# Scaling three of the four probability quarters on ScalarE instead of two

## The chip, the cores and the metric

The program runs on one core of a Trainium2 chip. A core has TensorE (PE, matrix products and transposes into the PSUM banks), VectorE (DVE), ScalarE (ACT), GpSimd (POOL, which here also issues the indirect gathers) and SyncE (SP, which issues the plain DMAs). Each engine works through its own queue of instructions in the order in which they were written, and the queues meet only at semaphores. The metric is the device time of one execution in microseconds; smaller is better.

## The reference

128 sequences of 64 tokens with 128 features go through one decoder layer of three blocks, each followed by a residual sum and a layer norm:

```
x = layernorm(x + self_attention(x))                 # 16 heads of 8, causal
x = layernorm(x + cross_attention(ctx, x))           # 16 heads of 64, keys = ctx tokens and x tokens
x = layernorm(x + experts(x))                        # 8 heads pick 1 of 2048 experts each

# inside cross_attention, for every sequence and head:
sim  = (q * scale) @ k.T                             # 64 x 128
attn = softmax(where(mask, sim, -max))               # exp(sim - top) / sum
out  = (attn @ v) @ Wout, then a layer norm of its own
```

The change touches the division of the softmax in the cross attention: the exponentials are multiplied by one over their row sum.

## The kernel before, in words

Two sequences make a pair, so there are 64 pairs. After a short preparation the self attention runs over all pairs as a block of its own, and its output stays on chip in `X`. Then the block `cross_attention_and_experts` runs over all pairs as a software pipeline. In its step s every engine does work of several pairs: cross attention of pair s, the closing norm of pairs s-1 and s-2, routing and gathers of pair s-3, and the expert sums of pairs s-4 and s-5. Nothing is scheduled by a program: each engine has a function `step(s)` that lists its work in the order of its queue, and `steps` writes it out for every s.

The probabilities of a pair are made in four quarters u = 0 to 3 (sequence u % 2, eight heads each), every one 128 partitions by 512 elements. A quarter goes this way:

- TensorE, `scores(n, u)`, into bank 0 or 1; VectorE, `tops(n, u)`, the negated row maxima; ScalarE, `exps(n, u)`, four exponentials with their row sums into `xprobs0` or `xprobs1` (u % 2); VectorE, `invert(n, u)`, the reciprocals of the sums in `xinv`.
- The scaling by `xinv`. In the kernel before, quarters 0 and 2 are scaled on GpSimd (`scale` at line 1138, one tensor_tensor of 512 columns, semaphore `scaled_pool`), quarters 1 and 3 on ScalarE (`scale` at line 1011, four activations of 128 columns, semaphore `scaled_act`).
- TensorE, `turn(n, u)`, four transposes, which wait for the scaling; ScalarE, `turn_copy(n, u)`, to `xprobs_t`; TensorE, `values(n, u)`; ScalarE, `z_copy(n, u)`; and after four quarters TensorE, `output(n)`.

The folded queries of a pair are made in four parts c = 0 to 3 in one PSUM bank (bank 4): TensorE, `queries(n, c)`, waits until ScalarE, `q_copy(n, c-1)`, has emptied the bank. The same bank also takes the transposed inputs (`inputs_turn`, emptied by `inputs_copy`) and the output product (`output`, read by VectorE in `out_moments` and `out_gain`), which `inputs_turn` of the next step waits for through the semaphore `y_read`.

Further work that the prediction speaks of: `gelu` on ScalarE (lines 1036 to 1048), with a table load ahead of it and one behind it; `louts` on VectorE (line 1401), which waits for it; `gather` on GpSimd (line 1155), eight indirect DMAs of a pair, which wait for `index` from VectorE (line 1331); and `kv_scales` on GpSimd, queued behind the gathers, for which ScalarE's `kv_norm` waits.

Of the kernel before, what the change touches and what calls it, by code (L numbers as in the profile page):

```python
# [45 lines left out]
def wait(eng, sem, value):  # L46

    if value > 0:
        eng.wait_ge(sem, value)
# [585 lines left out]
def cross_attention_and_experts(nc, bank, ctx_in, X, gb, kv_gb, fold_a, fold_b, ident, identb, ones_row, key_mask, eps_t,  # L635
# [12 lines left out]
    with ExitStack() as stack:  # L648
# [3 lines left out]
        def sem(name):  # L652
            return stack.enter_context(nc.semaphore(name))
# [46 lines left out]
        scaled_pool = sem("scaled_pool")  # L700
        scaled_act = sem("scaled_act")
# [114 lines left out]
        def _(pe):  # L816
# [42 lines left out]
            def turn(n, u):  # L859
                if not n.real():  # L860
                    return
                pe.wait_ge(scaled_act if u % 2 else scaled_pool, 2 * n.t + u // 2 + 1)
                wait(pe, turned_copied, 4 * n.t + u)
                for i in range(4):
                    last = nc.tensor.transpose(turned_ps[:, i * P:(i + 1) * P], probs[u % 2][:, i, :], ident[:, :])  # L865
                last.then_inc(turned, 1)
# [82 lines left out]
        def _(act):  # L949
            def kv_norm(n):  # L950
                if not n.real():
                    return

                wait(act, kv_shift_done, n.t + 1)
                wait(act, kv_gained, n.t)
                for b in range(2):
                    nc.scalar.activation(kv_hat[:, b, :], kv_in[n.slot][:, b, :], ACT.Identity, bias=kv_shift[:, b:b + 1],
                                         scale=kv_rstd[:, b:b + 1]).then_inc(kv_hat_done, 1)

            def out_norm(n):  # L960
                if not n.real():
                    return
                wait(act, o_shift_done, n.t + 1)
                nc.scalar.activation(X[:, n.t, :], o_resid[:, :], ACT.Identity, bias=o_shift[:, 0:1],
                                     scale=o_rstd[:, 1:2]).then_inc(x_normed, 1)

            def result_norm(n):
                if not n.real():
                    return
                act.wait_ge(e_shift_done, n.t + 1)  # L970
                wait(act, stored[n.slot], 16 * n.turn)
                nc.scalar.activation(result[n.slot][:, :], e_resid[n.slot][:, :], ACT.Identity, bias=e_shift[:, 0:1],
                                     scale=e_rstd[:, 0:1]).then_inc(result_done, 1)
# [7 lines left out]
            def inputs_copy(s, n, r):  # L981
                if n.real() or r.real():
                    act.wait_ge(turned_in, s.t + 2)
                if n.real():
                    wait(act, scores_done, 4 * (n.t - 1))
                    nc.scalar.activation(kv_t[n.slot][:, :, :].rearrange("p b k -> p (b k)"), kv_turn_ps,  # L986
                                         ACT.Copy).then_inc(kv_copied, 1)
                if r.real():
                    wait(act, hid_done, r.t - 1)
                    nc.scalar.activation(x_t[r.slot][:, :], x_turn_ps, ACT.Copy).then_inc(x_t_copied, 1)  # L990

            def q_copy(n, c):
                if not n.real():
                    return
                act.wait_ge(q_done, 4 * n.t + c + 1)
                wait(act, scores_done, 4 * (n.t - 1))
                nc.scalar.activation(q_t[n.slot][:, :, 4 * c:4 * c + 4, :].rearrange("p b h q -> p h b q"),  # L997
                                     q_ps.rearrange("p (h b q) -> p h b q", h=4, b=2), ACT.Copy).then_inc(q_copied, 1)

            def exps(n, u):  # L1000
                if not n.real():
                    return
                act.wait_ge(top_done, 4 * n.t + u + 1)
                wait(act, turned, 4 * n.t + u - 1)
                wait(act, inv_done, 4 * n.t + u - 1)
                for i in range(4):
                    nc.scalar.activation(probs[u % 2][:, i, :], scores_ps[u % 2][:, i * P:(i + 1) * P], ACT.Exp,  # L1007
                                         bias=ntop[u % 2][:, i:i + 1],
                                         accum_out=total[u % 2][:, i:i + 1]).then_inc(exp_done, 1)

            def scale(n, u):
                if not n.real():
                    return
                act.wait_ge(inv_done, 4 * n.t + u + 1)
                for i in range(4):
                    last = nc.scalar.activation(probs[u % 2][:, i, :], probs[u % 2][:, i, :], ACT.Copy,  # L1016
                                                scale=inv[u % 2][:, i:i + 1])
                last.then_inc(scaled_act, 1)

            def turn_copy(n, u):  # L1020
                if not n.real():
                    return
                act.wait_ge(turned, 4 * n.t + u + 1)
                wait(act, z_done, 4 * n.t + u - 1)
                nc.scalar.activation(probs_t[u % 2][:, :], turned_ps, ACT.Copy).then_inc(turned_copied, 1)

            def z_copy(n, u):
                if not n.real():
                    return
                b, half = u % 2, u // 2  # L1030
                act.wait_ge(z_done, 4 * n.t + u + 1)
                wait(act, y_done, n.t - 1)
                nc.scalar.activation(z_t[n.slot][:, 8 * half:8 * half + 8, b, :],  # L1033
                                     z_ps.rearrange("p (h q) -> p h q", h=8), ACT.Copy).then_inc(z_copied, 1)
# [15 lines left out]
            def act_copy(n):  # L1050
                if not n.real():
                    return
                act.wait_ge(act_turned, n.t + 1)
                wait(act, out_done, n.t)
                nc.scalar.activation(act_t[:, :, :].rearrange("p c k -> p (c k)"), act_turn_ps,
                                     ACT.Copy).then_inc(act_copied, 1)

            def step(s):
                q_copy(s.at(1), 3)
                kv_norm(s.at(2))  # L1060
                z_copy(s, 3)
                exps(s.at(1), 1)
                result_norm(s.at(-5))
                out_norm(s.at(-1))
                turn_copy(s.at(1), 0)
                scale(s.at(1), 1)
                exps(s.at(1), 2)
                inputs_copy(s.at(1), s.at(2), s.at(-1))
                turn_copy(s.at(1), 1)
                z_copy(s.at(1), 0)  # L1070
                q_copy(s.at(2), 0)
                exps(s.at(1), 3)
                q_copy(s.at(2), 1)
                turn_copy(s.at(1), 2)
                gelu(s.at(-3))
                z_copy(s.at(1), 1)
                act_copy(s.at(-3))
                scale(s.at(1), 3)
                q_copy(s.at(2), 2)
                exps(s.at(2), 0)  # L1080
                z_copy(s.at(1), 2)
                turn_copy(s.at(1), 3)
# [3 lines left out]
        def _(pool):  # L1086
# [51 lines left out]
            def scale(n, u):  # L1138
                if not n.real():
                    return  # L1140
                pool.wait_ge(exp_done, 4 * (4 * n.t + u + 1))
                pool.wait_ge(inv_done, 4 * n.t + u + 1)
                nc.gpsimd.tensor_tensor(  # L1143
                    probs[u % 2][:, :, :], probs[u % 2][:, :, :],
                    inv[u % 2][:, :].rearrange("p (i k) -> p i k", k=1).broadcast_to([P, 4, P]),
                    ALU.mult).then_inc(scaled_pool, 1)
# [25 lines left out]
            def step(s):  # L1172
                scale(s, 0)
                result_scale(s.at(-6))
                out_scale(s.at(-2), 1)
                kv_affine(s.at(1))
                bias_x(s.at(-1))
                out_scale(s.at(-1), 0)
                scale(s, 2)
                gather(s.at(-3), (3, 4, 5))  # L1180
                gather(s.at(-3), (0, 1, 2))
                gather(s.at(-3), (6, 7))
                kv_scales(s.at(2))
# [3 lines left out]
        def _(dve):  # L1187
# [8 lines left out]
            def invert(n, u):  # L1196
                if not n.real():
                    return
                dve.wait_ge(exp_done, 4 * (4 * n.t + u + 1))
                wait(dve, scaled_act if u % 2 else scaled_pool, 2 * n.t + u // 2)  # L1200
                nc.vector.reciprocal(inv[u % 2][:, :], total[u % 2][:, :]).then_inc(inv_done, 1)  # L1201

            def kv_moments(n):
# [363 lines left out]
```

## Time and profile before

| what | value |
|---|---|
| median of 3 runs | 1806.74 us (1804.57 to 1809.47) |
| the profiled execution | 1806.86 us |
| its span in the profile | 1805.1 us |
| busy: PE, DVE, ACT, POOL | 94%, 93%, 85%, 70% |
| `exps` on ScalarE, L1007 ACTIVATE | 1024 of 361 ns |
| scaling on ScalarE, L1016 | 512 of 389 ns |
| scaling on GpSimd, L1143 | 128 of 1039 ns |
| indirect gathers on GpSimd, L1155 | 512 of 1027 ns |

The span runs from the first to the last instruction; 1.76 us lie around it. The cross attention and the experts take the span from about 345 us on. A row of a timeline gives the start, the duration, the engine, the line and what is written and read; in brackets stands how long the engine was idle before it and who ended that. Durations of neighbouring instructions on ScalarE and VectorE overlap, so what one of them takes of its queue is the distance between two starts, not its duration.

### The profile page before, as it was taken

The page shows a single profiled execution, that of the slowest core. Times are in us where ns is not written, and L with a number is a line of the kernel's source. Part 1 is how long each engine was busy: PE and PEld are TensorE (multiplying, and loading weights), DVE is VectorE, ACT ScalarE, POOL GpSimd, SP SyncE. Part 2 cuts the span into 40 slices and gives each one's busy share as a digit, 9 for nine tenths or more (in the row PEclk, how much of TensorE's full clock was granted, in tenths as well). Part 3 has the DMA queues.
Part 4 walks back from the last instruction along what each step waited for, and adds up shares of the span by engine and source line. Part 5 has one row for each costly group of instructions (what it writes and reads, how often), then busy time and mean ns, then how long its engine had stood idle before and what let it go on. Part 6 is the DMA issues. An engine that isn't in the chain of part 4 may idle for free.

```text
span 1805.1 us, 49416 instructions
## 1 busy us (share of the span) xinstructions
PE 1690.8 (94%) x13738; PEld 1302.6 (72%) x13738; DVE 1671.6 (93%) x7268; ACT 1534.7 (85%) x4806; POOL 1256.3 (70%) x2011
## 2 busy tenths in 40 slices
PE   4999999599999999999999999999999999999961
PEld 3677777477777777777777777777777777777730
DVE  4999999337999999999999999999999999999997
ACT  1888888388999999999999999999999999999932
POOL 3677777436777777777777777777777777777662
PEclk8999999799999999999999999999999999999975
DMA  4222222001111111111111111111111111111010
GB/s 117 55 65 62 61 62 63 21 8 28 26 28 31 28 25 26 40 33 32 28 33 33 35 32 32 30 32 33 32 30 32 35 32 29 30 35 27 22 24 17
DMA packets 131555, 65.07 MB, mean 36 GB/s; under 512 B 75392, under 2 KB 122880, under 8 KB 131284
## 3 DMA queue, kind: packets, MB, share of 16 engines
q1 hardware_dynamic: 90324, 34.13, 7.4%
q0 software_dynamic: 40960, 27.78, 6.2%
q8 instruction: 115, 1.88, 0.4%
q14 instruction: 156, 1.28, 0.2%
HBM read 227.03 MB, written 4.19 MB: 128 GB/s over the span
## 4 chain that ended last, share of the span: by engine, by line
PE 57%; DVE 12%; issue 5%; ACT 5%; SPq 1%; DMA 1%; POOL 1%; DVEq 0%; ACTq 0%; POOLq 0%
PE bank L839 11%; PE bank L891 9%; PE bank L873 9%; PE bank L855 9%; PE bank L882 9%; PE bank L865 5%; DVE prod L1401 2%; DVE bank L1390 2%; DVE key_y L1312 1%; PE bank L917 1%; DVE bank L1434 1%; PE bank L850 1%; PE bank L822 1%; PE bank L900 1%; ACT xprobs L1007 1%
## 5 line engine op out<-in xcount | busy, mean ns | idle before, releaser
L1155 POOL DMA_INDIRECT rows<-in_table,index x512 | 525.9, 1027 | 205.2 <-issue 138.9
L1007 ACT ACTIVATE xprobs<-bank,ntop 128x128 f32<-128x128 f32 x1024 | 357.0, 361 | 0.0
L855 PEld LDWEIGHTS bank<-kv_t,xq_t 128*128 128x128 f32 x2048 | 250.5, 193 | 61.6 <-issue 60.6
L839 PEld LDWEIGHTS bank<-kv_t,fold_a 128*128 128x128 f32 x2048 | 251.3, 194 | 41.7 <-ACT kv_t L986 39.7
L891 PE MATMUL bank<-fold_g,ex_t 128*128 128x512 f32 x512 | 269.4, 608 | 10.4 <-DVE row_hit L1276 5.6
L839 PE MATMUL bank<-kv_t,fold_a 128*128 128x128 f32 x2048 | 277.0, 279 | 1.8 <-ACT xq_t L997 1.3
L855 PE MATMUL bank<-kv_t,xq_t 128*128 128x128 f32 x2048 | 272.1, 276 | 0.0
L873 PE MATMUL bank<-xprobs_t,kv 128*128 128x512 f32 x512 | 264.6, 599 | 0.0
L1390 DVE SCALAR_TENSOR_TENSOR bank<-rows,lin_g,bank 128x256 f32<-128x256 f32 x512 | 246.1, 481 | 0.4
L882 PE MATMUL bank<-fold_b,z_t 128*128 128x128 f32 x2048 | 239.3, 275 | 0.7 <-ACT z_t L1033 0.7
L882 PEld LDWEIGHTS bank<-fold_b,z_t 128*128 128x128 f32 x2048 | 233.8, 192 | 1.5 <-ACT z_t L1033 1.5
L1007 ACT ACTIVATION_READ_ACCUMULATOR xprobs<-bank,ntop 128x1 f32 x1024 | 208.3, 203 | 0.0
L1401 DVE CUSTOM_DVE_ANT_0 prod<-act_h,rows 128x256 f32<-128x256 f32 x512 | 191.1, 420 | 2.2 <-ACT act_h L1044 0.2
L1193 DVE TENSOR_REDUCE ntop<-bank 128x4 f32<-128x512 f32 x256 | 173.7, 678 | 18.7 <-PE bank L855 18.6
L997 ACT ACTIVATE xq_t<-bank 128x512 f32<-128x512 f32 x256 | 149.6, 584 | 41.5 <-PE bank L839 41.5
L555 POOL TENSOR_TENSOR probs<-probs,inv 128x1024 f32<-128x1024 f32 x64 | 121.7, 1902 | 83.6 <-DVE inv L622 83.6
L1434 DVE SCALAR_TENSOR_TENSOR bank<-rows,lout_g,bank 128x128 f32<-128x128 f32 x512 | 176.1, 344 | 1.1
L865 PEld LDWEIGHTS bank<-ident,xprobs 128*128 128x128 f32 x1024 | 123.9, 141 | 67.2 <-issue 35.2
L1143 POOL TENSOR_TENSOR xprobs<-xprobs,xinv 128x512 f32<-128x512 f32 x128 | 133.0, 1039 | 54.4 <-DVE xinv L1201 47.7
L1016 ACT ACTIVATE xprobs<-xprobs,xinv 128x128 f32<-128x128 f32 x512 | 161.9, 389 | 0.0
L1033 ACT ACTIVATE z_t<-bank 128x512 f32<-128x512 f32 x256 | 150.6, 588 | 4.8 <-PE bank L873 4.7
L865 PE MATMUL bank<-ident,xprobs 128*128 128x128 f32 x1024 | 153.8, 273 | 0.4 <-ACT xprobs L1016 0.4
(161 smaller groups left out, 3795.0 us busy)
## 6 DMA issues: line engine op xcount, KB each, us to landing
x_t<-in_xT SPq DMA_DIRECT2D x128, 64.0 KB, 2.1
rows<-in_table,index POOLq DMA_INDIRECT x512, 2.8
xqk_t<-in_xT SPq DMA_DIRECT2D x64, 64.0 KB, 2.1
x_row<-in_x SPq DMA_DIRECT2D x64, 64.0 KB, 2.3
kv_in<-in_ctx SPq DMA_DIRECT2D x128, 32.0 KB, 2.1
kv_in<-X SPq DMA_DIRECT2D x128, 32.0 KB, 1.9
result<-result SPq DMA_DIRECT2D x64, 64.0 KB, 1.5
factors<-in_wq_t SPq DMA_DIRECT2D x1, 512.0 KB, 4.5
```

Of the source, the lines that this page charges most:

```text
L839: last = nc.tensor.matmul(q_ps[:, h * P:(h + 1) * P], fold_a[:, 4 * c + h, :], x_tokens, start=True, stop=True)
L855: last = nc.tensor.matmul(ps[:, i, :], q_t[n.slot][:, b, h:h + 2, :].rearrange("p h q -> p (h q)"), kv_t[n.slot][:, b, :], start=False, st ...
L865: last = nc.tensor.transpose(turned_ps[:, i * P:(i + 1) * P], probs[u % 2][:, i, :], ident[:, :])
L873: nc.tensor.matmul(z_ps, kv[n.slot][:, u % 2, :], probs_t[u % 2][:, :], start=True, stop=True).then_inc(z_done, 1)
L882: last = nc.tensor.matmul(y_ps, z_t[n.slot][:, h, :, :].rearrange("p b q -> p (b q)"), fold_b[:, h, :], start=(h == 0), stop=(h == HEADS - 1))
L891: nc.tensor.matmul(sims_ps, x_t[n.slot][:, :], fold_g[:, 4 * c:4 * c + 4, :].rearrange("p h k -> p (h k)"), start=True, stop=True).then_in ...
L1007: nc.scalar.activation(probs[u % 2][:, i, :], scores_ps[u % 2][:, i * P:(i + 1) * P], ACT.Exp, bias=ntop[u % 2][:, i:i + 1], accum_out=tot ...
L1155: nc.gpsimd.indirect_dma_start(out=rows[n.slot][:, h, :], out_offset=None, in_=table, in_offset=bass.IndirectOffsetOnAxis(ap=index[n.slot] ...
L1193: nc.vector.tensor_reduce(ntop[u % 2][:, :], scores_ps[u % 2].rearrange("p (i k) -> p i k", i=4), AX_X, ALU.max, negate=True).then_inc(top ...
L1390: nc.vector.scalar_tensor_tensor(hid_ps[:, 0:FFN], weights, lin_g[:, h:h + 1], hid_ps[:, 0:FFN], ALU.mult, ALU.add).then_inc(hidden_step, 1)
L1401: nc.vector.tensor_tensor_reduce(prod[:, h, :], act_h[:, :], rows[n.slot][:, h, A_OUT:A_OUT + FFN], 1.0, 0.0, ALU.mult, ALU.add, lout[:, h ...
L1434: nc.vector.scalar_tensor_tensor(e_resid[n.slot][:, :] if h == FH else out_ps[:, 0:DIM], weights, lout_g[:, h:h + 1], out_ps[:, 0:DIM], AL ...
```

## The change

Quarter 2 is scaled on ScalarE too. Its call goes out of GpSimd's `step` and into ScalarE's, between `z_copy` of quarter 0 and the `q_copy` of the next pair's first part. The semaphores are counted anew: `scaled_act` now rises three times a pair, `scaled_pool` once.

```
--- before.py
+++ after.py
@@ -859,7 +859,7 @@
             def turn(n, u):
                 if not n.real():
                     return
-                pe.wait_ge(scaled_act if u % 2 else scaled_pool, 2 * n.t + u // 2 + 1)
+                pe.wait_ge(scaled_act if u else scaled_pool, 3 * n.t + u if u else n.t + 1)
                 wait(pe, turned_copied, 4 * n.t + u)
@@ -1068,6 +1068,7 @@
                 inputs_copy(s.at(1), s.at(2), s.at(-1))
                 turn_copy(s.at(1), 1)
                 z_copy(s.at(1), 0)
+                scale(s.at(1), 2)
                 q_copy(s.at(2), 0)
                 exps(s.at(1), 3)
                 q_copy(s.at(2), 1)
@@ -1176,7 +1177,6 @@
                 kv_affine(s.at(1))
                 bias_x(s.at(-1))
                 out_scale(s.at(-1), 0)
-                scale(s, 2)
                 gather(s.at(-3), (3, 4, 5))
@@ -1197,7 +1197,7 @@
                 dve.wait_ge(exp_done, 4 * (4 * n.t + u + 1))
-                wait(dve, scaled_act if u % 2 else scaled_pool, 2 * n.t + u // 2)
+                wait(dve, scaled_pool if u == 2 else scaled_act, n.t + 1 if u == 2 else 3 * n.t + (-1, 0, 0, 1)[u])
                 nc.vector.reciprocal(inv[u % 2][:, :], total[u % 2][:, :]).then_inc(inv_done, 1)
```

ScalarE's queue in the middle of the program, from the copy of the transposed inputs (`kv_t`) to the copy of quarter 2's transposes (`xprobs_t`), before:

```order
L986 ACTIVATE kv_t<-bank 128x256
L990 ACTIVATE ex_t<-bank 128x128
L1025 ACTIVATE xprobs_t<-bank 128x512
L1033 ACTIVATE z_t<-bank 128x8x64
L997 ACTIVATE xq_t<-bank 128x4x2x64
L1007 ACTIVATE xprobs,xtotal<-bank,ntop 128x128 x4
L997 ACTIVATE xq_t<-bank 128x4x2x64
L1025 ACTIVATE xprobs_t<-bank 128x512
```

And the same place with the change (`xq_t` is what `q_copy` writes, `z_t` what `z_copy` writes):

```order
L986 ACTIVATE kv_t<-bank 128x256
L990 ACTIVATE ex_t<-bank 128x128
L1025 ACTIVATE xprobs_t<-bank 128x512
L1033 ACTIVATE z_t<-bank 128x8x64
L1016 ACTIVATE xprobs<-xprobs,xinv 128x128 x4
L997 ACTIVATE xq_t<-bank 128x4x2x64
L1007 ACTIVATE xprobs,xtotal<-bank,ntop 128x128 x4
L997 ACTIVATE xq_t<-bank 128x4x2x64
L1025 ACTIVATE xprobs_t<-bank 128x512
```

Four activations of line 1016 have come in ahead of the first copy of the queries; the rest of the queue stands as it was.

GpSimd's queue in the middle of the program, from the bias of the norm (`x_bias`) over the gathers (`rows`) to the next pair's `kv_scales`, before:

```order
L1136 TENSOR_TENSOR x_bias<-X,gb 128x128
L1122 TENSOR_TENSOR o_eps<-o_mv,eps_t 128x1
L1125 TENSOR_TENSOR o_rstd<-o_eps,mhalf 128x1
L1143 TENSOR_TENSOR xprobs<-xprobs,xinv 128x512
L1155 DMA rows<-in_table,index 128x768 x8
L1094 TENSOR_TENSOR kv_eps<-kv_mv,eps_t 128x2
```

And with the change, where every line number of this engine is higher by one:

```order
L1137 TENSOR_TENSOR x_bias<-X,gb 128x128
L1123 TENSOR_TENSOR o_eps<-o_mv,eps_t 128x1
L1126 TENSOR_TENSOR o_rstd<-o_eps,mhalf 128x1
L1156 DMA rows<-in_table,index 128x768 x8
L1095 TENSOR_TENSOR kv_eps<-kv_mv,eps_t 128x2
```

One tensor_tensor has gone from ahead of the eight gathers. TensorE's and VectorE's queues hold the same work in the same order; only the semaphore that `turn` of quarter 2 and the `invert` calls wait for is another.

## Rows read from the trace of the kernel before

**Rows 1.** The page's part on the chain that ended last, shares by engine.
```profile
PE 57%; DVE 12%; issue 5%; ACT 5%; SPq 1%; DMA 1%; POOL 1%; DVEq 0%; ACTq 0%; POOLq 0%
```

**Rows 2.** Windows: length, busy us of PE, PEld, DVE, ACT, POOL, clock, DMA.
```profile
600.00:1700.00 1100.00, 1096.68 (x7289) 857.94 (x7287) 1092.82 (x5398) 1016.00 (x3311) 818.08 (x1276) 1.00 0.12 31
```

**Rows 3.** Waits from 600 to 1700 us: total, times, longest.
```profile
ACT kv_t L986 <- PE bank L826: 45.1, 51, 1.1
ACT xq_t L997 <- PE bank L839: 24.6, 102, 0.3
```

**Rows 4.** Timeline of ScalarE, a step in the middle: start, duration, instruction, idle before.
```profile
1005.87 0.36 ACT L1044 ACTIVATE act_h<-bank 128x256 f32<-128x256 f32 x1
...
1020.86 0.38 ACT L986 ACTIVATE kv_t<-bank 128x256 f32<-128x256 f32 x1 [0.73 <-PE bank L826]
...
1021.29 0.60 ACT L1025 ACTIVATE xprobs_t<-bank 128x512 f32<-128x512 f32 x1
1021.77 0.62 ACT L1033 ACTIVATE z_t<-bank 128x512 f32<-128x512 f32 x1
1022.67 0.60 ACT L997 ACTIVATE xq_t<-bank 128x512 f32<-128x512 f32 x1 [0.29 <-PE bank L839]
1023.17 0.36 ACT L1007 ACTIVATE xprobs<-bank,ntop 128x128 f32<-128x128 f32 x1
...
1023.51 0.37 ACT L1007 ACTIVATE xprobs<-bank,ntop 128x128 f32<-128x128 f32 x1
...
1024.86 0.60 ACT L997 ACTIVATE xq_t<-bank 128x512 f32<-128x512 f32 x1 [0.20 <-PE bank L839]
...
1027.37 0.36 ACT L1044 ACTIVATE act_h<-bank 128x256 f32<-128x256 f32 x1
```

**Rows 5.** Timeline of ScalarE, scaling of quarter 3 and its successor.
```profile
1008.71 1.26 ACT L1016 ACTIVATE xprobs<-xprobs,xinv 128x128 f32<-128x128 f32 x4
1009.88 0.57 ACT L997 ACTIVATE xq_t<-bank 128x512 f32<-128x512 f32 x1
```

**Rows 6.** Timeline of VectorE around the same step.
```profile
1019.80 0.35 DVE L1234 SCALAR_TENSOR_TENSOR o_row<-bank,o_mv,gb 128x128 f32<-128x128 f32 x1
1020.07 0.48 DVE L1390 SCALAR_TENSOR_TENSOR bank<-rows,lin_g,bank 128x256 f32<-128x256 f32 x1
...
1021.07 0.47 DVE L1390 SCALAR_TENSOR_TENSOR bank<-rows,lin_g,bank 128x256 f32<-128x256 f32 x1
...
1027.76 0.42 DVE L1401 CUSTOM_DVE_ANT_0 prod<-act_h,rows 128x256 f32<-128x256 f32 x1
```

**Rows 7.** Timeline of TensorE: inputs_turn, turn of quarter 2, second queries.
```profile
1020.30 0.41 PE L822 MATMUL bank<-ident,kv 128*128 128x128 f32 x2
...
1023.33 0.60 PE L865 MATMUL bank<-ident,xprobs 128*128 128x128 f32 x4
1023.77 1.06 PE L839 MATMUL bank<-kv_t,fold_a 128*128 128x128 f32 x8
```

**Rows 8.** Timeline of ScalarE: gelu at both ends of 58 steps, and of one step.
```profile
444.61 0.36 ACT L1044 ACTIVATE act_h<-bank 128x256 f32<-128x256 f32 x1
...
595.38 0.36 ACT L1044 ACTIVATE act_h<-bank 128x256 f32<-128x256 f32 x1
...
617.44 0.36 ACT L1044 ACTIVATE act_h<-bank 128x256 f32<-128x256 f32 x1
...
1696.96 0.36 ACT L1044 ACTIVATE act_h<-bank 128x256 f32<-128x256 f32 x1
```

**Rows 9.** Timeline of GpSimd: scaling of quarter 2, then the first gather.
```profile
1020.77 1.04 POOL L1143 TENSOR_TENSOR xprobs<-xprobs,xinv 128x512 f32<-128x512 f32 x1
1022.63 1.15 POOL L1155 DMA_INDIRECT rows<-in_table,index  x1 [0.82 <-DVE index L1331]
```

**Rows 10.** Timeline of ScalarE in the second step, while the pipeline fills.
```profile
364.31 0.60 ACT L997 ACTIVATE xq_t<-bank 128x512 f32<-128x512 f32 x1 [0.28 <-PE bank L839]
...
366.22 0.60 ACT L997 ACTIVATE xq_t<-bank 128x512 f32<-128x512 f32 x1
```

More of the change, by code:

```diff
@@ L861, in turn @@
                     return
-                pe.wait_ge(scaled_act if u % 2 else scaled_pool, 2 * n.t + u // 2 + 1)
+                pe.wait_ge(scaled_act if u else scaled_pool, 3 * n.t + u if u else n.t + 1)
                 wait(pe, turned_copied, 4 * n.t + u)
@@ L1070, in step @@
                 z_copy(s.at(1), 0)
+                scale(s.at(1), 2)
                 q_copy(s.at(2), 0)
@@ L1178, in step @@
                 out_scale(s.at(-1), 0)
-                scale(s, 2)
                 gather(s.at(-3), (3, 4, 5))
@@ L1199, in invert @@
                 dve.wait_ge(exp_done, 4 * (4 * n.t + u + 1))
-                wait(dve, scaled_act if u % 2 else scaled_pool, 2 * n.t + u // 2)
+                wait(dve, scaled_pool if u == 2 else scaled_act, n.t + 1 if u == 2 else 3 * n.t + (-1, 0, 0, 1)[u])
                 nc.vector.reciprocal(inv[u % 2][:, :], total[u % 2][:, :]).then_inc(inv_done, 1)
```

## The prediction

> **What bounds the kernel now.** I read the chain of waits first, then the busy time of a steady stretch, then the waits in it, then the timelines of one step. The chain by engine gives TensorE 57% of the span and ScalarE only 5% [rows 1], and from 600 to 1700 us TensorE is busy 1096.7 of 1100 us, VectorE 1092.8, ScalarE 1016.0 and GpSimd 818.1 [rows 2]. That looks like a kernel bound by TensorE, in which ScalarE has 7.6% to spare. Per step it is less clear. One step is the distance between two gelus on ScalarE, 1027.37 - 1005.87 = 21.50 us [rows 4]. TensorE and VectorE are both almost full, so what matters is where the queues hand over to each other. Following a step backwards from the gelu gives a ring:
>
> - gelu starts at 1005.87 and ends at 1006.23. VectorE's expert products (line 1401) need it; a step later gelu ends at 1027.73 and the first product starts at 1027.76 [rows 4, 6]. VectorE waits there.
> - VectorE then works without a break worth naming (7.2 us idle in 1100 [rows 2]) until it has read the output product: line 1234 ends at 1019.80 + 0.35 = 1020.15. TensorE's `inputs_turn` may overwrite that bank only then and starts at 1020.30 [rows 6, 7].
> - ScalarE's copy of the transposed inputs waited 0.73 us for those transposes and starts at 1020.86. From there ScalarE takes 1027.37 - 1020.86 = 6.51 us to the next gelu, with two short waits for TensorE on the way, both ahead of a `q_copy` (0.29 and 0.20 us) [rows 4].
>
> So although ScalarE idles more than TensorE, 6.51 us of every step are ScalarE's stretch of a closed ring, and the change puts its four activations into just that stretch. What they cost is what the two waits can't swallow.
>
> **The change part by part.**
>
> *Four activations more on ScalarE, between z_copy and q_copy.* The same four for quarter 3 start at 1008.71 and their successor starts at 1009.88: they take 1.17 us of the queue, and the last ends 1.26 us after the first start [rows 5]. The reciprocals that they need are old by then: GpSimd starts the same quarter's scaling at 1020.77 [rows 9], and the new place is reached at 1021.77 plus one distance of such a copy, 1021.77 - 1021.29 = 0.48 [rows 4], which is 1022.25. So there is no wait ahead of them. Now the stretch, step by step:
>
> - `q_copy` of part 0 starts at 1022.25 + 1.17 = 1023.42 instead of 1022.67: 0.75 later. The queue stood still there for 1022.67 - 1022.25 = 0.42 us (the wait of 0.29 is what shows of it behind the copy's end), and that much is swallowed.
> - The four exponentials of quarter 3 follow as closely as before. One takes 1023.51 - 1023.17 = 0.34 us of the queue, four take 1.36, so ScalarE was free at 1024.53 and stood until 1024.86, 0.33 us [rows 4]. Now it is free at 1024.53 + 0.75 = 1025.28.
> - Whether the next `q_copy` can start then hangs on TensorE. `turn` of quarter 2 (1023.33 before) needs the last scaling, which ends at 1022.25 + 1.26 = 1023.51; with the 0.15 us that `inputs_turn` needed after its release, that is 1023.66. The second `queries` (1023.77 before) needs the late `q_copy`, which ends at 1023.42 + 0.60 = 1024.02; with the same 0.15 it starts at 1024.17, 0.40 late, and ends at 1023.77 + 1.06 + 0.40 = 1025.23 [rows 4, 7]. That is just ahead of 1025.28, so ScalarE sets the start: 1025.28 instead of 1024.86, 0.42 us late.
> - Behind that the queue was gapless up to gelu, so gelu comes 0.42 us later, VectorE's products with it, and the next `inputs_turn` too. The step grows from 21.50 to 21.92 us.
>
> Queued behind the new activations are all of ScalarE's work and, through it, TensorE, which loses about the same 0.40 us at `turn` and `queries`. These are one delay and not two: both engines are late together when the ring comes round. The gain cannot be taken from the 0.73 us at the inputs copy, since that wait ends with the ring and moves along with it.
>
> The shortest count of the cost is 1.17 less all that stood idle (0.42 + 0.33), 0.42; the bounds are 0, if the ring had room that I do not see, and the whole 1.17. I take 0.42. Over the 58 steps between the gelus at 444.61 and 1696.96 [rows 8] that is +24.4 us.
>
> *What the longer step absorbs.* 58 steps took 1696.96 - 444.61 = 1252.35 us; 58 times 21.50 is 1247.0. So 5.35 us come from single steps that are longer, such as 617.44 - 595.38 = 22.06 [rows 8]. They come, as I read it, from late gathers, since GpSimd's `kv_scales` and VectorE's work on the gathered rows stand behind them. The gathers start from VectorE's `index`, which lies ahead of the delayed gelu, while what uses them lies behind it. So they gain 0.42 us of room, and the worst excess (22.06 - 21.50 = 0.56) shrinks to 0.14. I take 1.0 us as left, that is -4.3; bounds 0 and -5.35.
>
> *The tensor_tensor less on GpSimd.* It took 1.04 us, and the first gather behind it started at 1022.63 after 0.82 us of idle time that VectorE's `index` ended [rows 9]. Taking it away makes the idle time longer and starts no gather sooner. Zero, and it can't be below unless something else gains from a quiet GpSimd. VectorE doesn't: the product sum of line 1390 takes 0.47 us at 1021.07, while GpSimd scales, and 0.48 us at 1020.07, ahead of it [rows 6, 9].
>
> The Trainium skill, "SBUF — State Buffer", section on who interferes with whom, has a rule that speaks for a gain here: GpSimd and VectorE share a port pair, and a VectorE instruction with two SBUF inputs is blocked for the whole of a GpSimd instruction that reads SBUF. By the row above nothing is gained, as line 1390 reads one of its inputs from PSUM; the rule and the row then give the same zero, and only a VectorE instruction with two SBUF inputs beside the removed operation would make the sum smaller.
>
> *The semaphores.* The same number of waits on each engine, on counts that are reached in time: `invert` of quarter 0 now waits for a scaling on ScalarE that stands in the queue ahead of the exponentials that it waits for anyway. Zero, and no gain either, since no wait is dropped.
>
> *The fill.* Pairs 0 to 4 are scaled before the first gelu, where steps are shorter. In the second step the two `q_copy` start 366.22 - 364.31 = 1.91 us apart [rows 10], against 2.19 in the middle [rows 4]: the second one does not wait, so the loss there is 0.75 and not 0.42. I take two steps of 0.75 and three of 0.42, +2.8 us; bounds 0 and 5 times 1.17, 5.9. For the last pair I take zero: no further queries follow it.
>
> *The sum.* 24.4 - 4.3 + 2.8 = +22.9 us on the profiled execution's 1806.86 us (span 1805.1 and 1.76 around it), so 1829.8, rounded to 1830. The median of the runs, 1806.74, is the same within 0.1 us. Its own range: each step's 0.42 is built from rows rounded to 0.01 us and from a release of 0.15 us borrowed from another place, say 0.35 to 0.50 (20 to 29 us), with the other terms between their values and bounds: 1821 to 1839.
>
> **The rivals.**
>
> *ScalarE has room (no change).* ScalarE waited 45.1 us in 51 steps for the inputs copy and 24.6 us for the two `q_copy` [rows 3], 1.37 us a step, more than the 1.17 added. If TensorE set the step alone and the 0.73 us wait could take the shift, the loss would be 0: 1806.9. Against it: VectorE starts its products 0.03 us after gelu's end, so a later gelu is felt at once [rows 4, 6].
>
> *The late steps go and nothing is paid (faster).* GpSimd's queue is 1.04 us shorter in each step. If its lateness, and not VectorE's index, set the gathers, and ScalarE's room took the activations, all the 5.35 us of longer steps would go: 1801.5. It decides only if the first gather of a step started from the queue rather than from a wait, and it did not [rows 9]. This is the side on which the skill's port rule would work, too.
>
> *The second idle time is not usable (slower still).* If TensorE's delay at `turn` and `queries` were larger than I reckon, the second `q_copy` would wait for TensorE again and all 0.75 us would reach gelu: 58 times 0.75 is 43.5, less 5.35, plus 5 times 0.75: 1848.8. TensorE's late start by 0.40 speaks against it; it would need a release of 0.5 us instead of 0.15.
>
> *Everything added is paid (the change's full price).* 58 + 5 times 1.17 less 5.35: +68.4, 1875.2. The idle times before both `q_copy` would have to reappear, for which nothing in the rows speaks.
>
> **How the numbers follow.** Forecast 1830 us: 0.82. No change: 0.06. Faster, 1801.5: 0.04. Slower still, 1849: 0.07; the full price: 0.01. This kernel's measurement can tell about 0.3%, 5.4 us, from no change; the forecast's range begins 14 us above the time before. So faster 0.04, same 0.06, slower 0.90. The range that should hold the time 8 times in 10 is the forecast's own with a little on both sides for the unseen bounds of the cover and the fill: 1818 to 1842.
>
> **What would show it.** In the changed kernel: the distance between gelus in the middle 21.9 us and almost constant, with hardly any step above 22.0; the idle time before both `q_copy` on ScalarE gone; `inputs copy` still waiting 0.7 to 1.1 us; TensorE with a new wait of 0.3 to 0.4 us before `turn` of quarter 2 and the second `queries`, for ScalarE; VectorE idle about 0.4 us a step before the first product of line 1401 or before the similarities just ahead of it; the first gather still released by `index`. I am wrong if gelus stay 21.5 us apart (the ring had room), if they are 22.2 apart (a wait stays before the second `q_copy`), or if VectorE's instructions get shorter with GpSimd quiet.

## The result, and the profile after

The changed kernel takes 1833.34 us (median of 4 runs, 1832.12 to 1834.48) against 1806.67 us for the kernel before, measured beside it. The ratio is 1.0146, with a 95% interval of 1.0134 to 1.0159: 26.7 us slower. The forecast was 1830 (1818 to 1842), 23 us slower.

The window of the steady stretch, line for line the one of [rows 2] (length, then busy us of PE, PEld, DVE, ACT, POOL):

```profile
600.00:1700.00 1100.00, 1094.96 (x7151) 839.11 (x7150) 1076.62 (x5303) 1046.08 (x3451) 768.61 (x1201) 1.00 0.12 31
```

ScalarE's busy time rose from 1016.0 to 1046.1 us and it still isn't full. VectorE, which was busy for 1092.8 us, now idles for 23 us. TensorE looks as full as before, since its records cover nearly all the time in both traces.

ScalarE's stretch from the inputs copy to gelu, the counterpart of [rows 4], and the gelus at both ends of the 58 steps and of one step, as in [rows 8] (start, duration, instruction, idle before):

```profile
447.97 0.36 ACT L1044 ACTIVATE act_h<-bank 128x256 f32<-128x256 f32 x1
...
1013.14 0.38 ACT L986 ACTIVATE kv_t<-bank 128x256 f32<-128x256 f32 x1 [0.69 <-PE bank L826]
...
1014.55 1.27 ACT L1016 ACTIVATE xprobs<-xprobs,xinv 128x128 f32<-128x128 f32 x4
1015.72 0.59 ACT L997 ACTIVATE xq_t<-bank 128x512 f32<-128x512 f32 x1
...
1017.62 0.60 ACT L997 ACTIVATE xq_t<-bank 128x512 f32<-128x512 f32 x1
1018.11 0.59 ACT L1025 ACTIVATE xprobs_t<-bank 128x512 f32<-128x512 f32 x1
1018.72 1.28 ACT L1040 ACT_TABLE_LOAD   x1
...
1020.12 0.36 ACT L1044 ACTIVATE act_h<-bank 128x256 f32<-128x256 f32 x1
...
1042.10 0.36 ACT L1044 ACTIVATE act_h<-bank 128x256 f32<-128x256 f32 x1
...
1723.98 0.36 ACT L1044 ACTIVATE act_h<-bank 128x256 f32<-128x256 f32 x1
```

The stretch takes 1020.12 - 1013.14 = 6.98 us instead of 6.51, and the step 1042.10 - 1020.12 = 21.98 instead of 21.50 (the median step is 21.97). Neither `q_copy` shows a wait any more, while the inputs copy waits as long as ever. The waits of the same stretch (who waited for whom: total, times, longest) show what became of them, and who idles now:

```profile
POOL rows L1156 <- DVE index L1331: 101.4, 50, 2.6
...
PEld bank L865 <- ACT xprobs L1016: 67.2, 100, 0.9
...
ACT kv_t L986 <- PE bank L826: 43.8, 50, 1.1
...
DVE best_x L1268 <- PE bank L891: 11.1, 43, 0.3
DVE prod L1401 <- ACT act_h L1044: 7.3, 45, 0.2
```

Against [rows 3] the lines `ACT xq_t L997 <- PE` are gone and `ACT kv_t` is the same (43.8 against 45.1 us). TensorE's weight loads wait for ScalarE's scalings for 67.2 us, in two quarters of a step. In the kernel before they did so in one quarter, for 21.0 us (the same view of it):

```profile
PEld bank L865 <- ACT xprobs L1016: 21.0, 50, 0.4
```

So 46 us of that wait are new, and they belong to quarter 2. VectorE waits 0.37 us a step (18.4 us in 50) for the similarities and for gelu, and GpSimd's first gather is still released by VectorE's index, after about 1 us more of idle time than in [rows 9].

### The profile page after: what moved, and what is told of

Read it like the earlier page. It is cut to its first block, busy times and chain, and to the rows that moved or that the text cites. A ratio compares the mean times of both kernels' runs of the same rounds, so it can differ in the third digit from the quotient of the medians.

```text
span 1832.7 us, 49544 instructions
## 1 busy us (share of the span) xinstructions
PE 1715.0 (94%) x13738; PEld 1300.1 (71%) x13738; DVE 1675.2 (91%) x7268; ACT 1597.6 (87%) x5062; POOL 1212.3 (66%) x1947
## 4 chain that ended last, share of the span: by engine, by line
PE 65%; ACT 9%; issue 3%; DVE 3%; POOL 1%; DMA 0%; SPq 0%; ACTq 0%; DVEq 0%; POOLq 0%
PE bank L855 12%; PE bank L882 12%; PE bank L839 10%; PE bank L891 9%; PE bank L873 9%; PE bank L865 7%; ACT xprobs L1016 3%; ACT z_t L1033 2%; PE bank L917 2%; PE bank L850 1%; PE bank L900 1%; ACT xprobs_t L1025 1%; PE bank L822 1%; ACT ex_t L990 1%; PE bank L908 1%
## 5 line engine op out<-in xcount | busy, mean ns | idle before, releaser
L1156 POOL DMA_INDIRECT rows<-in_table,index x512 | 543.7, 1062 | 272.7 <-DVE index L1331 135.7
L839 PE MATMUL bank<-kv_t,fold_a 128*128 128x128 f32 x2048 | 281.8, 281 | 1.3 <-ACT xq_t L997 0.8
L1390 DVE SCALAR_TENSOR_TENSOR bank<-rows,lin_g,bank 128x256 f32<-128x256 f32 x512 | 244.7, 478 | 0.4
L1016 ACT ACTIVATE xprobs<-xprobs,xinv 128x128 f32<-128x128 f32 x768 | 244.2, 398 | 0.0
L1007 ACT ACTIVATION_READ_ACCUMULATOR xprobs<-bank,ntop 128x1 f32 x1024 | 215.4, 210 | 0.0
L865 PEld LDWEIGHTS bank<-ident,xprobs 128*128 128x128 f32 x1024 | 118.9, 141 | 94.7 <-ACT xprobs L1016 86.2
L997 ACT ACTIVATE xq_t<-bank 128x512 f32<-128x512 f32 x256 | 150.5, 588 | 11.8 <-PE bank L839 11.7
L1025 ACT ACTIVATE xprobs_t<-bank 128x512 f32<-128x512 f32 x256 | 150.2, 587 | 0.0
```

The source lines that it names most:

```text
L839: last = nc.tensor.matmul(q_ps[:, h * P:(h + 1) * P], fold_a[:, 4 * c + h, :], x_tokens, start=True, stop=True)
L1156: nc.gpsimd.indirect_dma_start(out=rows[n.slot][:, h, :], out_offset=None, in_=table, in_offset=bass.IndirectOffsetOnAxis(ap=index[n.slot] ...
L1390: nc.vector.scalar_tensor_tensor(hid_ps[:, 0:FFN], weights, lin_g[:, h:h + 1], hid_ps[:, 0:FFN], ALU.mult, ALU.add).then_inc(hidden_step, 1)
```

## The experiments

All times stand beside runs of the kernel before on the same chip; the medians of those runs were 1805.6 to 1807.9 us. "Step" is the median distance between gelus in the profile, over the same 58 steps: 21.50 before, 21.97 after.

**How much ScalarE can swallow: two and three of the four activations.** The edit is in ScalarE's `scale`:

```
-                for i in range(4):
+                for i in range(2 if u == 2 else 4):     # and 3 in the second kernel
```

> The changed kernel with only two of the four activations that scale quarter 2 (the other half of the quarter stays unscaled). Ring theory (ScalarE's stretch from the inputs copy to gelu closes the step, and has 0.42 + 0.33 = 0.75 us of idle time): 0.58 us added is swallowed whole, gelus 21.50 us apart in most steps, late steps as in the kernel before, 1806 to 1809 us. Rival, the cost goes with ScalarE's added work: half of the 26.7 us, 1820 us.

> The changed kernel with three of the four activations (a quarter of quarter 2 stays unscaled). Ring theory: 0.88 - 0.75 = 0.13 us a step, less some of the late steps, plus 1 to 2 us in the fill: 1809 to 1816 us, gelus 21.6 us apart. Rival, cost in proportion to the added work: 1827 us.

Measured: with two 1804.69 us, ratio 0.9992 (0.9982 to 1.0001), step 21.50. With three 1815.58 us, ratio 1.0051 (1.0034 to 1.0068), step 21.67. The gelus of one step in each (two activations, then three):

```profile
1004.87 0.36 ACT L1044 ACTIVATE act_h<-bank 128x256 f32<-128x256 f32 x1
...
1026.37 0.36 ACT L1044 ACTIVATE act_h<-bank 128x256 f32<-128x256 f32 x1
```

```profile
1008.96 0.36 ACT L1044 ACTIVATE act_h<-bank 128x256 f32<-128x256 f32 x1
...
1030.63 0.36 ACT L1044 ACTIVATE act_h<-bank 128x256 f32<-128x256 f32 x1
```

The first two activations are free; the third costs 0.17 us a step and the fourth 0.30, as much as the 0.29 us that one takes of the queue. So there is a threshold, between 0.58 and 0.88 us of added work. Counted back from the costs, what is swallowed is 0.88 - 0.17 = 0.71 us with three and 1.17 - 0.47 = 0.70 with four, a little less than the 0.75 of the two waits. Cost in proportion to the added work is ruled out: it wanted 1820 and 1827 us.

**The same load at the same place.** The scaling of quarter 3 is dropped from ScalarE's queue, where it stood behind gelu; quarter 2's stays where the change put it.

```
                 act_copy(s.at(-3))
-                scale(s.at(1), 3)
                 q_copy(s.at(2), 2)
```

(`turn` of quarter 3 waits for the reciprocals instead, and the counts follow.)

> The changed kernel without the scaling of quarter 3 on ScalarE (it stays unscaled): ScalarE then has as much work as in the kernel before, but quarter 2's scaling stands inside its stretch from inputs copy to gelu, while what was taken out stood behind gelu. Ring theory: place decides, the time of the changed kernel stays, 1830 to 1834 us, with a longer wait at the inputs copy. Rival, ScalarE's load decides: back to 1807 us.

Measured: 1830.39 us, ratio 1.0133 (1.0116 to 1.0149), step 21.93. The window of this kernel, columns as above, and a pair of its gelus:

```profile
600.00:1700.00 1100.00, 1094.94 (x7166) 845.41 (x7165) 1076.70 (x5310) 1001.73 (x3260) 764.12 (x1202) 1.00 0.12 30
```

```profile
993.19 0.36 ACT L1047 ACTIVATE act_h<-bank 128x256 f32<-128x256 f32 x1
...
1015.12 0.36 ACT L1047 ACTIVATE act_h<-bank 128x256 f32<-128x256 f32 x1
```

ScalarE is busy for 1001.7 us, less than the 1016.0 of the kernel before, and the kernel is still 24 us slower. The place of the work decides, not its amount.

**Another order of ScalarE's queue.** The first `q_copy` goes ahead of `z_copy` of quarter 0, so that TensorE gets its two inputs in time:

```
                 turn_copy(s.at(1), 1)
-                z_copy(s.at(1), 0)
                 scale(s.at(1), 2)
                 q_copy(s.at(2), 0)
+                z_copy(s.at(1), 0)
```

> The changed kernel with ScalarE's queue in another order: scaling of quarter 2, then the first q_copy, then z_copy of quarter 0. TensorE's turn and second queries then get what they wait for about as early as TensorE reaches them. Ring theory: ScalarE's stretch to gelu is as long as before the reorder, less the 0.07 us left of the wait ahead of the second q_copy: gelus 21.91 apart, 1827 to 1832 us. Rival, the step grew because TensorE waits at turn and queries: those waits are gone, 1805 to 1810 us.

Measured: 1830.39 us, ratio 1.0132 (1.0115 to 1.0149), step 21.95; everything is computed. Its waits:

```profile
PEld bank L865 <- ACT xprobs L1016: 42.8, 100, 0.4
...
DVE prod L1401 <- ACT act_h L1044: 22.7, 47, 0.5
```

TensorE's wait for scalings fell from 67.2 to 42.8 us, half of the 46 us that were new, and won 3 us at most. What remains is gelu: VectorE now waits for it, 22.7 us in 47 waits, 0.48 us each. ScalarE's stretch in this kernel, and TensorE's second `queries`, which the second `q_copy` reads:

```profile
1009.02 0.38 ACT L986 ACTIVATE kv_t<-bank 128x256 f32<-128x256 f32 x1 [0.94 <-PE bank L826]
...
1013.43 0.64 ACT L997 ACTIVATE xq_t<-bank 128x512 f32<-128x512 f32 x1
1013.91 0.65 ACT L1025 ACTIVATE xprobs_t<-bank 128x512 f32<-128x512 f32 x1
1014.58 1.28 ACT L1040 ACT_TABLE_LOAD   x1
...
1015.99 0.36 ACT L1044 ACTIVATE act_h<-bank 128x256 f32<-128x256 f32 x1
```

```profile
1011.93 1.06 PE L839 MATMUL bank<-kv_t,fold_a 128*128 128x128 f32 x8
```

`queries` is done at 1012.99, 0.44 us before its `q_copy` starts. Yet the stretch is 1015.99 - 1009.02 = 6.97 us, only 0.01 shorter than with the change's order.

**Gelu without its table loads, in both orders.** `ACT.Gelu` is replaced by a copy, so ScalarE's stretch to it is 1.3 us shorter, and a step has 2.6 us less work on ScalarE; the values of gelu are not computed. The dummy activation ahead of it (line 1040), which called for gelu's table, becomes an exponential too (not among the lines here).

```
-                    nc.scalar.activation(act_h[:, :], hid_ps[:, 0:FFN], ACT.Gelu).then_inc(gelu_done, 1)
+                    nc.scalar.activation(act_h[:, :], hid_ps[:, 0:FFN], ACT.Copy).then_inc(gelu_done, 1)
```

> The changed kernel with gelu replaced by a copy, so that the two table loads of 1.28 us around it fall away. If the step is closed only through gelu: about 21.5 us between gelus. If, as the forecast's numbers have it, TensorE's wait for the late first q_copy costs it 0.40 to 0.47 us by itself, that stays: 21.8 to 21.95 us, 1820 to 1832 us.

> The reordered changed kernel (scaling, first q_copy, then z_copy of quarter 0) with gelu replaced by a copy and so without the table loads. Ring theory: here only gelu's lateness costs anything, so the step falls to what TensorE and VectorE have to do themselves, 21.4 to 21.55 us between gelus, 1797 to 1807 us. Rival, ScalarE's load or TensorE's waits set the step in this order too: 21.8 us or more, over 1820 us.

Measured: 1823.66 us, ratio 1.0090 (1.0071 to 1.0108), step 21.84, with the change's order; 1804.37 us, ratio 0.9982 (0.9972 to 0.9992), step 21.46, with the other one. The pairs of gelus, of the change's order and of the other:

```profile
1013.64 0.39 ACT L1044 ACTIVATE act_h<-bank 128x256 f32<-128x256 f32 x1
...
1035.48 0.38 ACT L1044 ACTIVATE act_h<-bank 128x256 f32<-128x256 f32 x1
```

```profile
1005.15 0.38 ACT L1044 ACTIVATE act_h<-bank 128x256 f32<-128x256 f32 x1 [0.17 <-DVE bank L1390]
...
1026.63 0.38 ACT L1044 ACTIVATE act_h<-bank 128x256 f32<-128x256 f32 x1 [0.17 <-DVE bank L1390]
```

This separates two ways in which the change closes the step. One goes through TensorE: the late scaling and the late first `q_copy` hold it up, and as it has no slack anywhere else, 21.84 us result even if gelu is early. The other goes through gelu, VectorE and back, and gives 21.95 even if TensorE is served in time. Only with both opened does the step fall, and then to 21.46 us. That this lies below the 21.50 of the kernel before says nothing on the change, since that kernel wasn't run without its table loads. ScalarE's smaller load isn't what helps: the first of the two kernels has it too and is still 16 us above the kernel before.

**GpSimd relieved, and nothing else.** The kernel before, without GpSimd's scaling of quarter 2, which stays unscaled:

```
                 out_scale(s.at(-1), 0)
-                scale(s, 2)
                 gather(s.at(-3), (3, 4, 5))
```

> The kernel before with GpSimd's scaling of quarter 2 left out and nothing put in its place (the quarter stays unscaled; turn waits for the reciprocals instead). Forecast's term: zero for the steady step, 21.50 us between gelus, since the first gather is released by VectorE's index either way; 1803 to 1808 us. Rival, GpSimd's queue or a port that it shares with VectorE costs something: late steps gone or shorter VectorE instructions, 1801 us or less.

Measured: 1804.12 us, ratio 0.9991 (0.9982 to 1.0000), step 21.50. The steady step does not move. A gain of 1.5 us may come from the longer steps (the 58 steps took 3.3 us more than 58 times the median here, 5.4 before), but the interval reaches 1.

**VectorE frees the bank earlier.** In the kernel before, and in the reordered changed kernel:

```
                 out_moments(s.at(-1))
-                hidden_sum(s.at(-4), 0)
                 out_gain(s.at(-1))
+                hidden_sum(s.at(-4), 0)
```

> The kernel before with one thing moved on VectorE: out_gain, which frees the bank for inputs_turn, stands ahead of the first hidden_sum instead of behind it. Ring theory: the ring gets about 0.25 us shorter (0.38 of the product sum less some latency), so TensorE's own work sets the step, 21.43 instead of 21.50, and late steps are partly covered: 1797 to 1804 us. Rival, VectorE or TensorE is simply full in every step: 1805 to 1808 us.

> The reordered changed kernel (scaling, first q_copy, then z_copy) with out_gain ahead of the first hidden_sum on VectorE too. Ring theory: VectorE's part of the ring is shorter by about 0.25 us, gelus 21.66 to 21.75 apart instead of 21.91: 1812 to 1822 us. Rival, ScalarE's stretch alone sets the step, whatever VectorE does: 1828 to 1832 us.

Measured: in the kernel before 1809.94 us, ratio 1.0027 (1.0017 to 1.0037), step 21.60: slower, where I expected a gain. In the reordered changed kernel 1823.09 us, ratio 1.0102 (1.0086 to 1.0117), step 21.84: 17.5 us above the kernel before it and not 24.1 as without the edit, a gain of 6.6 us. The first one's VectorE at its products (timeline), with the gelu that they need:

```profile
1005.50 0.36 ACT L1044 ACTIVATE act_h<-bank 128x256 f32<-128x256 f32 x1
```

```profile
1006.16 0.21 DVE L1276 TENSOR_TENSOR row_hit<-bank,best_x 128x64 f32<-128x64 f32 x1
1006.28 0.41 DVE L1401 CUSTOM_DVE_ANT_0 prod<-act_h,rows 128x256 f32<-128x256 f32 x1
```

and its VectorE where the calls were swapped, then the same place in the kernel before (there `hidden_sum` stands between moments and their aggregate; L1234 and the second L1390 are in [rows 6]):

```profile
1019.00 0.28 DVE L1225 BATCH_NORM_STATS2 o_stats<-bank 128x6 f32<-128x128 f32 x1
1019.31 0.18 DVE L1232 BATCH_NORM_AGGREGATE o_mv<-o_stats 128x2 f32<-128x6 f32 x1
1019.52 0.35 DVE L1234 SCALAR_TENSOR_TENSOR o_row<-bank,o_mv,gb 128x128 f32<-128x128 f32 x1
1019.79 1.00 DVE L1390 SCALAR_TENSOR_TENSOR bank<-rows,lin_g,bank 128x256 f32<-128x256 f32 x2
1020.71 0.17 DVE L1201 RECIPROCAL xinv<-xtotal 128x4 f32<-128x4 f32 x1
```

```profile
1019.00 0.30 DVE L1225 BATCH_NORM_STATS2 o_stats<-bank 128x6 f32<-128x128 f32 x1
1019.21 0.47 DVE L1390 SCALAR_TENSOR_TENSOR bank<-rows,lin_g,bank 128x256 f32<-128x256 f32 x1
1019.59 0.17 DVE L1232 BATCH_NORM_AGGREGATE o_mv<-o_stats 128x2 f32<-128x6 f32 x1
...
1020.46 0.17 DVE L1201 RECIPROCAL xinv<-xtotal 128x4 f32<-128x4 f32 x1
```

Gelu ends at 1005.86, and VectorE comes to its products 0.42 us later: it doesn't wait for gelu any more, its own queue sets the step. The swap makes that queue longer, by 0.25 us: from the moments to `xinv` it is 1020.71 - 1019.00 = 1.71 us instead of 1020.46 - 1019.00 = 1.46. It brings two pairs of dependent instructions together. Moments and aggregate now start 0.31 us apart instead of the 0.21 that the moments took of the queue before, with a product sum filling the rest (+0.10). And two product sums of line 1390, of which the second adds to what the first wrote, now stand next to each other and take 1020.71 - 1019.79 = 0.92 us instead of 0.38 + 0.39 (+0.15). The step grew by 0.10 and not by 0.25, so VectorE had about 0.15 us of slack in the kernel before, the time that it waited for gelu, and its own work is 21.60 - 0.25 = 21.35 us a step. Where the change has given it 0.4 us of slack, the same swap pays.

**Half on each engine, everything computed.**

```
+                for i in range(2 if u == 2 else 4):                  # ScalarE
+                    probs[u % 2][:, at:4, :], probs[u % 2][:, at:4, :],   # GpSimd, at = u
```

> A kernel with the full result: of quarter 2 two activations (half) on ScalarE at the place of the change, the other half in one shorter tensor_tensor on GpSimd at its old place. Ring theory: 0.58 us on ScalarE fits into the 0.75 us of idle time and is free; GpSimd gets 0.5 us shorter and gives back a part of the late steps: 1803 to 1807 us, the same as before within 0.3%. Rival, cost by ScalarE's added work: 1820 us.

Measured: 1808.13 us, ratio 1.0003 (0.9994 to 1.0013), step 21.50. The two activations are free here as well. Whatever the shorter operation on GpSimd should give back isn't seen. Among the kernels with the full result none beats the one before.

## Why the prediction was right, point by point

- *The ring and its stretch on ScalarE.* Right. With the same load, the place alone makes 24 us; and the stretch grew by 0.47 us, the step by 0.47. The chain of waits and TensorE's busy share would have hidden this: ScalarE had 5% of the chain [rows 1].
- *The two idle times as what is swallowed, 0.42 + 0.33.* Right as a mechanism, shown by the threshold between two and three activations. As a size it missed: not all of the idle time is usable. Predicted 0.42 us a step, measured 0.47, which is 58 x 0.05 = 2.9 us and most of what the forecast lacks. The step of the working that came out otherwise is TensorE's second `queries`. In the rows below (TensorE, changed kernel) it starts 1016.45 - 1013.14 = 3.31 us after the inputs copy, against 2.91 before: 0.40 late, as reckoned. But it then takes 1.13 us and not 1.06: its first weight load starts 0.03 us ahead of its first matmul and not 0.11, so less of it is hidden beneath the matmuls ahead. It ends at 1017.58, and the second `q_copy` starts at 1017.62. ScalarE would have been free at 1017.22 + 0.34 = 1017.56, by the start of its last exponential. TensorE, not ScalarE, sets that start, by 0.06 us.

```profile
1015.87 0.66 PE L865 MATMUL bank<-ident,xprobs 128*128 128x128 f32 x4
1016.45 1.13 PE L839 MATMUL bank<-kv_t,fold_a 128*128 128x128 f32 x8
```

The weight loads of these `queries`, changed kernel and kernel before (its matmuls start at 1023.77 [rows 7]):

```profile
1016.42 0.97 PEld L839 LDWEIGHTS bank<-kv_t,fold_a 128*128 128x128 f32 x8
```

```profile
1023.66 0.97 PEld L839 LDWEIGHTS bank<-kv_t,fold_a 128*128 128x128 f32 x8
```

This wait isn't the whole of it. In the reordered kernel it is gone, and the stretch is still 6.97 us, where the forecast's sum for a stretch without idle time gives 6.51 + 0.42 = 6.93. The table load ahead of gelu starts 0.02 us behind the end of the last copy in both kernels. Where the queue ran without a gap, that copy took 0.65 us and not 0.59, so the table load starts 0.67 us behind the copy's start and not 0.61. The idle time had let ScalarE's instructions end sooner behind their starts, and distances between starts don't show that: a gapless stretch costs more than the distances taken from one with gaps.

- *"One delay and not two."* Right for the sum, since they don't add; but I had taken ScalarE's as the one that counts. The kernels without table loads show two loops of nearly the same length, 21.84 through TensorE and 21.95 through gelu. Mending either one alone is worth 3 us or 11 us of the 27, each measured against its own kernel before.
- *What the longer step absorbs.* Predicted -4.3 us. The 58 steps took 1723.98 - 447.97 = 1276.01 us, and 58 times 21.97 is 1274.3, so 1.7 us of longer steps are left of 5.35: -3.7. Right in kind, a little large. That hardly any step would be above 22.0 us was wrong: 12 of 58 are, the longest 22.24. That late gathers are what makes a step long I only read from the order of the work; no run took them away. The trace of the kernel before shows one thing more that makes a step long. GpSimd's scaling of quarter 0 and VectorE's line 1351, in a step of 21.94 us (gelus at 1330.11 and 1352.05):

```profile
1337.82 1.04 POOL L1143 TENSOR_TENSOR xprobs<-xprobs,xinv 128x512 f32<-128x512 f32 x1
```

```profile
1338.18 0.70 DVE L1351 SCALAR_TENSOR_TENSOR gate_out<-index,gate_all 128x8 f32<-128x8 uint32 x1
```

Line 1351 takes 0.16 us in most steps. Here it takes 0.70 and ends 0.02 us behind GpSimd's instruction. In 7 of the 58 steps it takes 0.38 us or more, each time up to the end of that scaling; all seven are longer steps. In the changed kernel these are five, of 0.36 to 0.43 us. This is quarter 0's scaling, which both kernels leave on GpSimd.
- *GpSimd's operation removed: zero.* Right for the steady step, by the run that does only this. 1.5 us for the late steps can't be excluded (interval to 1.0000), against 26.7. The first gather starts on VectorE's index, as before. VectorE's product sums of line 1390 take 0.48 us in all three kernels. By the rule of the Trainium skill, "SBUF — State Buffer", section "Who interferes with whom", a VectorE instruction with two SBUF inputs contends with a GpSimd instruction that reads SBUF. The trace agrees, but not at the removed operation: line 1351 has two such inputs and is the one that quarter 0's scaling holds up, by up to 0.5 us (the point above), while beside quarter 2's scaling VectorE has no large instruction of that kind.
- *The fill.* Predicted 2.8 us, measured by the first gelu 447.97 - 444.61 = 3.4. The other kernels' first gelus lie between 442.7 and 445.2 whatever was changed, so this term can't be told better than to some 1.5 us.
- *The last pair.* Taken as zero. From the last of the 58 steps to the end of the span it is 1832.7 - 1723.98 = 108.7 us against 108.1, so 0.6 more.
- *The rivals.* "ScalarE has room" is what two activations find and four don't. "The second idle time is not usable" was true by 0.05 of its 0.33 us, and of these the reordered kernel gives back only 0.01 in the stretch.

Sum of the traces: 3.4 + 23.7 + 0.6 = 27.6 us of span (1832.7 - 1805.1); the medians differ by 26.7.

## What to carry to other kernels

An engine that idles can still own a piece of the loop that sets the step: follow one step backwards through the hand-overs until the same instruction comes again, and ask which stretch of that loop new work falls into. What such a stretch can swallow is the idle time inside it (and a little less than all of it), not the idle time at its start, which moves along with the loop. Where several engines are full, a mend has to open all the loops at once: here one was worth 3 us alone, the other 11, both together all 27, and a swap that shortens the loop but puts dependent instructions side by side lost 4 us on a full VectorE and won 7 where VectorE had slack.

## What the runs showed that I had not expected

The limits of the kernel before lie close to each other: the ring at 21.50 us, VectorE's own work at about 21.35 (by the swap), and TensorE's at no more than the 21.46 of the reordered kernel without table loads. And in the swap on the reordered kernel the step fell by 0.11 us, not by the 0.2 to 0.3 I had put down: TensorE's waits there explain it (total, times, longest), with one of them in the timeline, the read of the bank that frees it, and `inputs_turn`:

```profile
PEld bank L865 <- ACT xprobs L1016: 43.1, 101, 0.4
...
PEld bank L917 <- ACT act_t L1055: 22.3, 50, 0.5
```

```profile
992.68 0.71 PE L917 MATMUL bank<-out_w,act_t 128*128 128x130 f32 x4 [0.26 <-ACT act_t L1055]
...
1004.06 0.38 PE L822 MATMUL bank<-ident,kv 128*128 128x128 f32 x2
```

```profile
1003.37 0.35 DVE L1234 SCALAR_TENSOR_TENSOR o_row<-bank,o_mv,gb 128x128 f32<-128x128 f32 x1
```

Gelu reaches TensorE by a way of its own, through the copy of its transposes (L1055) and the product behind it (L917), which now waits for it in every step; from there TensorE works through to the next `inputs_turn`. The trace says which of the two ways sets the 21.84 us in that kernel. VectorE has read the bank at 1003.72, and `inputs_turn` starts 0.34 us later, not the 0.15 of [rows 6, 7]: it waits no longer for VectorE but for its turn in TensorE's own queue. So the way through TensorE's product holds that step; no run has taken it away to test this.
